# First chunk of the latent-query weights on VectorE, with its first four products taken ahead of its low half

## The diff under test

Latent-query chunk 0 is rounded by VectorE, and its low half is made by VectorE instead of GpSimd. Its six products with slice 0 of x are reordered: four that read only the rounded half of the weights (with x's rounded half, then with its low half) wait for that half alone, and the last two wait for the low half. The six products with slice 1 of x are as before.

```diff
-START_ON_VECTOR = ("k01 k02 k03 k05 k10 k11 lq3 q05 q06 v04 v10 v11").split()
+START_ON_VECTOR = ("k01 k02 k03 k05 k10 k11 lq0 lq3 q05 q06 v04 v10 v11").split()
...
-HI_ON_VECTOR = (("k", 0, 0),)
+HI_ON_VECTOR = (("k", 0, 0), ("lq", 0))
...
-                if name == "lq":
+                if (name, *a) == ("lq", 0, 0):
+                    hi, lo = (t[:, CHUNK_NO["lq", 0] % SPLIT] for t in (w_hi, w_lo))
+                    pe.wait_ge(*lo_done(("x", "xT", 0)))
+                    pe.wait_ge(*hi_done(("lq", 0)))
+                    for moving in (xT_hi, xT_lo):
+                        for l in range(2):
+                            nc.tensor.matmul(BANK[l][:], hi[:, P * l:P * (l + 1)], moving[:, 0], start=moving is xT_hi, stop=False)
+                    pe.wait_ge(*lo_done(("lq", 0)))
+                    for l in range(2):
+                        nc.tensor.matmul(BANK[l][:], lo[:, P * l:P * (l + 1)], xT_hi[:, 0], start=False, stop=False)
+                elif name == "lq":
                     c, odd = a
                     k = 2 * c + odd
                     for l in range(2):
```

## The program it belongs to

```python
q  = x @ w_q;  k = x @ w_k;  v = x @ w_v      # 32 query heads, 8 key heads of 128
lq = x @ w_lq                                 # (2, 512, 1024) @ (1024, 256)
lk = lq @ w_lk;  lv = x @ w_lv                # 32 latent heads
# rope on q, k, lk; causal softmax attention over (k, v) and over (lk, lv)
x = layernorm(x + attn @ w_o + lat @ w_lo)
x = layernorm(x + fake_quant(x) @ fake_quant(ctx))
x = layernorm(x + fp8_scaled(x) @ fp8_scaled(w_ffn))
```

## Baseline

| what | value |
|---|---|
| time, median of 3 (range) | 595.18 us (594.86 to 595.18) |
| the profiled execution's own time | 576.97 us |
| its span on the slowest core | 575.1 us |
| busy: PE, DVE, ACT, POOL | 563.6 (98%), 383.9 (67%), 323.3 (56%), 359.7 (63%) us |
| share of PE in the chain that ended last | 90% |

### Its profile

How to read it: one execution, slowest core, us unless ns; L and a number is a source line. 1 busy time by engine, 2 the same in 40 slices (tenths; PEclk the granted TensorE clock), 3 DMA queues, 4 the chain that set the end, 5 groups by cost and what they waited for, 6 DMA issues and landing times.

```text
span 575.1 us, 9077 instructions; the slowest of 8 cores (571.2 to 575.1 us)
## 1 busy us (share of the span) xinstructions
PE 563.6 (98%) x3126; PEld 488.3 (85%) x3126; DVE 383.9 (67%) x687; ACT 323.3 (56%) x626; POOL 359.7 (63%) x266
## 2 busy tenths in 40 slices
PE   7999999999999999999999999999999999999996
PEld 4888887887998899889888998998899889889785
DVE  3349988888657564754676866567655895656775
ACT  4433455565644655665466746665675565589440
POOL 3247795694475676667485977595676674645700
PEclk8999999999999999999999999999999999999999
DMA  7953374474265447535658567776436575673201
GB/s 190 285 173 95 114 197 133 148 238 129 58 219 166 126 112 227 193 113 164 200 182 263 149 193 219 230 213 197 131 113 219 185 267 179 217 252 124 78 1 38
DMA packets 49582, 96.76 MB, mean 168 GB/s; under 512 B 5632, under 2 KB 6016, under 8 KB 48512
## 3 DMA queue, kind: packets, MB, share of 16 engines
q1 hardware_dynamic: 49536, 96.17, 54.6%
HBM read 95.62 MB, written 0.52 MB: 167 GB/s over the span
## 4 chain that ended last, share of the span: by engine, by line
PE 90%; POOL 3%; DMA 2%; ACT 2%; DVE 1%; issue 1%; POOLq 0%; SPq 0%; DVEq 0%; ACTq 0%
PE bank L975 23%; PE bank L977 23%; PE bank L976 23%; PE bank L1150 9%; PE bank L1110 4%; PE bank L1120 3%; POOL w_lo L515 3%; PE bank L1139 2%; PE bank L1186 1%; DMA w_raw<-weights 1%; DMA w_raw<-xs 1%; PE bank L1208 1%; PE bank L1064 1%; ACT w_hi L539 1%; ACT wf_sb L612 0%
## 5 line engine op out<-in xcount | busy, mean ns | idle before, releaser
L515 POOL TENSOR_TENSOR w_lo<-w_raw,w_hi 128x512 fp32r<-128x512 f32 x222 | 306.4, 1401 | 167.2 <-ACT w_hi L539 162.3
L539 ACT ACTIVATE w_hi<-w_raw 128x512 fp32r<-128x512 f32 x243 | 147.3, 627 | 88.5 <-PE bank L977 74.5
L975 PE MATMUL bank<-pT_hi,xr_hi 128*128 128x512 f32 (+2 forms) x192 | 66.1, 344 | 0.0
L977 PE MATMUL bank<-pT_hi,xr_lo 128*128 128x512 f32 (+2 forms) x192 | 65.1, 339 | 0.0
L976 PE MATMUL bank<-pT_lo,xr_hi 128*128 128x512 f32 (+2 forms) x192 | 64.7, 337 | 0.0
L1150 PEld LDWEIGHTS bank<-y,w_lv 128*128 128x128 f32 x512 | 62.6, 192 | 2.3
L1150 PE MATMUL bank<-y,w_lv 128*128 128x128 f32 x512 | 64.4, 275 | 0.0
L594 ACT ACTIVATE y<-bank 128x512 f32<-128x512 f32 x64 | 37.9, 593 | 34.5 <-PE bank L1139 34.5
L796 DVE TENSOR_SCALAR probs<-probs,row_inv 128x512 f32<-128x512 f32 (+1 forms) x64 | 55.5, 868 | 2.3
L564 ACT ACTIVATE probs<-probs,row_min 128x512 f32<-128x512 f32 (+1 forms) x64 | 40.9, 639 | 18.6 <-DVE row_min L786 18.4
L521 POOL TENSOR_TENSOR lk_lo<-turned,lk_hi 128x512 fp32r<-128x512 f32 x32 | 43.5, 1358 | 10.2 <-ACT lk_hi L548 10.2
(11 more groups left out here) (201 smaller groups left out, 1318.7 us busy)
## 6 DMA issues: line engine op xcount, KB each, us to landing
w_raw<-weights SPq DMA_DIRECT2D x244, 256.0 KB, 3.4
w_lv<-lv_weights SPq DMA_DIRECT2D x64, 256.0 KB, 4.1
w_raw<-xs SPq DMA_DIRECT2D x16, 256.0 KB, 4.0
ctx_sb<-ctx_rows SPq DMA_DIRECT2D x4, 1024.0 KB, 8.4
wf_sb<-ffn_weights SPq DMA_DIRECT2D x4, 1024.0 KB, 8.8
xr_last<-x_last SPq DMA_DIRECT2D x1, 512.0 KB, 3.9
x_own<-x_rows SPq DMA_DIRECT2D x1, 512.0 KB, 5.3
out<-y_sb SPq DMA_DIRECT2D x2, 256.0 KB, 2.3
```

What stands on the lines that cost most here:

```text
L515: nc.gpsimd.tensor_tensor(w_lo[:, s], w_raw[:, n % RAW], w_hi[:, s].bitcast(F32), ALU.subtract).then_inc(lo_pool, 1)
L539: nc.scalar.activation(dest, w_raw[:, n % RAW], ACT.Copy).then_inc(hi_scalar, 1)
L975: nc.tensor.matmul(dst, still[0], move[0], start=start, stop=False)
L977: return nc.tensor.matmul(dst, still[1], move[0], start=False, stop=stop)
```

## Expected

TensorE, 98% busy, was taken to bound the kernel. Core 0's 1.6 us plus 1.4 to 1.6 us made 3.2 us; the slowest core's gain, 1.1 or 2.5 us, was taken as 2.2: 593.0 us, between 591.8 and 595.1 us.

## Timing with the edit

The kernel after takes 594.98 us (median of 6, 594.52 to 595.52), the kernel before, timed with it, 595.02 us (median of 6, 574.92 to 595.29): 0.04 us apart, where 2.2 us had been forecast. Where both kernels came out near 595 us, their medians are 595.18 us (four executions) and 594.98 us (six).

A forecast was written before the change was run, and what follows sets the result against it.

The forecast's parts named there:

- the 3.2 us that were read from the slowest core of one profile: Core 0 against core 1, which kept its clock and ended at 571.9 us: 1.6 us earlier start plus 1.4 to 1.6 us.
- the 1.1 or 2.5 us forecast for the slowest of eight: Gain of the slowest core: 1.1 us if some core meets core 3's late start and lost clock, 2.5 us if none does.
- The gain read off the profiled execution was subtracted from the timed median: Whole kernel: a gain of 2.2 us, worked out from profiled core spans, was taken to give a time of 593.0 us.
- What TensorE gains at the start stays to the end: From the first latent-query products on: TensorE, 98% busy, hardly waits from about 10 us, so the gain there should stay.
- The first product starts 1.6 us earlier: Core 0, first latent-query product: start near 8.46 us instead of 10.04 us, 1.6 us earlier.
- Another 1.4 to 1.6 us from the stretch at half clock that goes: Core 0, after its idle time: without the 3.3 us stretch at clock 0.50, another 1.4 to 1.6 us goes.
- The slowest core falls to 572.6 or 574.0 us of span: Slowest of eight cores: near 574.0 us if some core meets core 3's late start and lost clock, near 572.6 if none.
- the weaker of the two cases: Some core meets core 3's late start and later lost clock: slowest core near 574.0 us, a gain of 1.1 us.
- The way to be slower: the earlier work lengthens the wait for the rotated queries: On a core like core 3: wait costs another 1.3 us over its 0.6 us gain, giving 595.9 us; slower had chance 0.08.

## Review

### Why the prediction was wrong

The forecast was 593.0 us, a gain of 2.2 us; measured were 594.98 us after and 595.02 us before, timed together. The main cause is this. In these executions a pair of cores held at 0.81 of TensorE's clock sets the time, in either kernel: in the profiled one of the kernel after, such a stretch lasted 163 us and made its cores 592.2 to 592.7 us long, beside 571.1 to 574.1 us on the cores without it, and in each of its six executions at least one pair had a mean clock near 0.947, which is that of such a stretch. And what a core gains at the start is about half a microsecond (0.54 us on one chip, 0.65 us on another, with cores of the two kernels compared at the same mean clock over many executions), not the 3.2 us that were read from the slowest core of one profile, nor the 1.1 or 2.5 us forecast for the slowest of eight. Where both kernels came out near 595 us on the first chip, their medians are 0.2 us apart.

- **The gain read off the profiled execution was subtracted from the timed median.** This step failed first. The gap from 577 to 595 us was taken for a constant, and it is a stretch at 0.81 of the clock that the profiled execution did not have: an execution with the stretch took 594.52 us for a span of 592.7 us, one without it 576.97 us for 575.1 us, so the constant part is under 2 us. The cores that were to set the time, 0 and 5 with their late start, were the slowest only of that one execution. In a timed one near 595 us the slowest is a core of a pair that is held at 0.81, and it has the gain of a typical core.
- **What TensorE gains at the start stays to the end.** Right. At equal clock the kernel after is 0.54 us shorter per core on one chip (0.41 to 0.68) and 0.65 us on another (0.37 to 0.93). A kernel that held the first latent-query products back to 10.8 us in the mean, from 9.1 us, was 2.2 to 2.4 us longer.
- **The first product starts 1.6 us earlier.** This term was mis-sized. It is the case of core 0, where the chunk landed at 8.01 us. Chunks mostly land before 7.8 us, when TensorE is still busy with the key chunk. In four profiles of the kernel after (32 cores) the first product starts at 8.53 us in the mean, in two of the kernel before (16 cores) at 9.11 us: 0.58 us earlier. That this is nearly the 0.54 us found at the end is partly luck, as it depends on how many cores ran their key chunk at half rate (7 of 32 after, 1 of 16 before). On the cores that did not, and had no stretch at 0.50, the next key product after the twelve latent-query ones came at 10.97 us and not at 11.74 us, 0.77 us earlier; on those that did, it came no earlier (13.04 us, and 12.81 us on the one core of the kernel before). As 13 of 80 cores are of the second kind, that makes an estimate of 0.64 us. With the products reordered alone, 0.38 us of the 0.77 us were there; with VectorE making both halves and the old order, 0.47 us.
- **Another 1.4 to 1.6 us from the stretch at half clock that goes.** On core 0 of the kernel before, 1.97 us of idle time ahead of the first latent-query product were followed by 3.4 us at 0.50. The cost was read rightly: on the two cores with that stretch the keys' rotation on VectorE began 31.5 us after the first latent-query product, on the others 29.8 to 30.0 us. But only two of eight cores had it in the first profile and none in the second profile of the same kernel, so it is no part of a typical core's time.
- **The slowest core falls to 572.6 or 574.0 us of span.** This can be seen only among cores without a stretch at 0.81, and it is not shown. In the profiles the longest such core is 574.1 us after and 575.1 us before, near the weaker of the two cases. But the two executions of the kernel before that took 574.92 and 575.52 us had a longest core of about 573.0 and 573.6 us (an estimate, with the 1.9 us between the time and the span), and in another execution of the kernel after the longest of six such cores was 574.0 us. The reason was another one as well: not a long wait for the rotated queries, but a core whose key chunk ran at half rate until 10 us, and whose first latent-query product came at 10.53 us, later than on any core before. In all four profiles of the kernel after the latest of eight cores started at 9.99 to 10.55 us; in the two of before at 10.07 us. The latest core did not start earlier at all.
- **The way to be slower: the earlier work lengthens the wait for the rotated queries.** It did not come about. On the two cores without a stretch at 0.81 that started earliest after the change (7.56 and 7.84 us) that wait was 1.1 us; it had been 1.9 us on core 3 of the kernel before. Its price was also added up wrongly: a core that ends at 575.3 us is 0.2 us over the 575.1 us of the slowest core before, so it makes 595.4 us and not 595.9 us.
- **What stays open.** The prediction had no term for the clock of the pairs, and whether the change moves it is not settled. On the first chip two of six executions of the kernel before came out near 575 us and none of six after. Whether the earlier start makes the stretch more likely could not be tried, since the other chips had it in every execution of every kernel. There the median of the kernel after was 0.7 to 1.1 us above that of the kernel before run beside it in each of three jobs. The slowest pair's clock was lower by 0.002 (-0.0043 to 0.0001) without the executions that ran over 6 us longer than the rest, and by 0.007 (0.002 to 0.013) with them; four of 30 executions after and one of 41 before were so long. A price in clock, as large as the gain or larger, is thus hinted at and not shown. Against dense work at the start as its cause speaks that a pause ahead of the first latent-query products did not take the stretches away, had three such long executions of 16, and made the time 1.6 and 2.2 us longer.

### What to carry to other kernels

When the timed executions and the profiled one of one kernel differ by 3%, find out first which of them the profile shows: compare granted clocks and spans of all cores before any difference of single microseconds is carried from one to the other. With the time set by the slowest of eight cores, a shorter wait is worth what it takes off the latest core; take the landing, and the moment at which the waiting engine comes free, from all cores and not from the slowest core's rows. To see a gain that the clock hides, compare cores of the two kernels at equal mean clock over many executions. Before some executions are left out as outliers, count them for each kernel: here they decide whether the clock after the change looks lower. And a second part of a change is worth what it adds to the first, which a comparison at a point shortly behind both, in the traces, told better here than the end of the kernel did.

### What the runs showed of the hardware

- Beside 1.00 and 0.50 the granted clock has a level of 0.81. It holds the two cores of a pair together, with dense work before it and no idle time just ahead of it. It costs less than its level says: a product every 0.26 us in place of 0.23 us, and 20 us over 163 us, of which 0.19 would be 31 us. In the profiles it began at 10.2 to 10.4 us on the first chip and at 11 to 15 us on the others; when the latent-query products were put off to about 11 us it began at 18.2 to 21.1 us.
- How long it holds differs between chips and between pairs: once for 163 us on the first chip; in pieces of 15 us with pauses of 6 to 300 us on two pairs of each of the others; and, in the kernel after, for up to 138 and 317 us at a time on the two slowest pairs of the third. There the median clocks of the four pairs are 0.936, 0.919, 0.867 and 0.838 in the kernel before and 0.946, 0.917, 0.869 and 0.834 in the kernel after, so it is more a matter of the pair than of the kernel. One execution of the kernel after ranged from 597.5 to 641.5 us over its cores, as two lines of its list of cores show:

```profile
core 1: 597.5 us, clock 0.927
...
core 7: 641.5 us, clock 0.834
```

- The clock column can print 1.00 over a stretch at half rate at the start of a program. On core 2 of the kernel after, 7 products in two microseconds beside 11 two microseconds later, with 1.00 in both:

```profile
8.00:10.00 2.00, 2.00 (x7) 1.60 (x6) 1.58 (x3) 1.48 (x4) 0.00 (x0) 1.00 1.04 296
10.00:12.00 2.00, 2.00 (x11) 1.65 (x10) 1.09 (x2) 1.10 (x2) 0.69 (x1) 1.00 0.77 197
```

  One or two of eight cores did this in nine of the ten profiles, of either kernel, and it cost them about 1.8 us: in the kernel after, their first latent-query product came 4.9 us after the first key product, on the other cores 3.1 us.
